# A two-sweep attention and FFN kernel: the second sweep's reloads move from GpSimd's DMA queue to SyncE's

**Profiler page.** One profiled execution on the slowest core, in us unless ns is written; L12 is line 12 of the kernel. 1 busy time (PEld: TensorE's weight loads), 2 busy tenths in 40 slices (PEclk: granted clock), 3 DMA queues, 4 the chain that ended last, 5 costly groups with the idle time before them and its releaser, 6 DMA issues.

```text
span 2128.1 us, 32514 instructions; the slowest of 8 cores (2092.9 to 2128.1 us)
## 1 busy us (share of the span) xinstructions
PE 1424.0 (67%) x10400; PEld 815.5 (38%) x10400; DVE 1229.4 (58%) x1968; ACT 744.0 (35%) x992; POOL 141.6 (7%) x177
## 2 busy tenths in 40 slices
PE   0068778687787787878869626565656575748485
PEld 0034434334334333343434313435353453627182
DVE  0076486684884856848757475545545362626354
ACT  0034232242242422423324124444444352626263
POOL 0001001001010010010101110000000000000000
PEclk9999889788997897979989758888878787979787
DMA  8721220320402204113021361505050404141221
GB/s 144 118 70 50 80 109 11 115 84 16 153 31 89 100 10 128 71 36 133 30 79 70 97 158 42 149 11 149 11 147 14 139 21 129 32 117 44 79 51 40
DMA packets 75229, 168.08 MB, mean 79 GB/s; under 512 B 38080, under 2 KB 38208, under 8 KB 69952
## 3 DMA queue, kind: packets, MB, share of 16 engines
q0 software_dynamic: 21200, 90.18, 15.5%
q1 hardware_dynamic: 53872, 75.81, 11.8%
HBM read 113.55 MB, written 67.11 MB: 85 GB/s over the span
## 4 chain that ended last, share of the span: by engine, by line
PE 43%; DMA 17%; DVE 17%; issue 12%; ACT 10%; DVEq 1%; POOL 0%; SPq 0%; ACTq 0%; POOLq 0%
PE PS L541 6%; DVE s_cv L282 6%; PE PS L598 5%; PE PS L569 5%; DMA s_q<-q_sp 4%; DMA s_vr<-vt_sp 4%; PE PS L908 3%; PE PS L1073 3%; PE PS L1076 3%; PE PS L957 3%; PE PS L960 3%; PE PS L628 3%; PE PS L912 3%; PE PS L467 2%; DMA s_wq<-wqkv 2%
## 5 line engine op out<-in xcount | busy, mean ns | idle before, releaser
L467 PE MATMUL PS<-s_xnfm,s_wq 128*128 128x512 bf16 x1536 | 376.3, 407 | 66.3 <-ACT s_vh L490 44.0
L282 DVE SCALAR_TENSOR_TENSOR s_cv<-s_vh,s_cw,s_cv 128x512 bf16<-128x512 bf16 x384 | 326.8, 851 | 43.7 <-DVE s_cv L282 4.1
L928 DVE RECIPROCAL s_rr<-PS 128x512 f32<-128x512 f32 x64 | 214.9, 3357 | 116.3 <-PE PS L912 116.2
L975 ACT ACTIVATE s_er<-PS,s_con 128x768 bf16<-128x768 f32 (+5 forms) x256 | 226.3, 887 | 153.4 <-PE PS L960 152.7
L467 PEld LDWEIGHTS PS<-s_xnfm,s_wq 128*128 128x128 bf16 x1536 | 156.4, 103 | 283.2 <-issue 127.4
L957 PE MATMUL PS<-s_q,s_kr 128*128 128x128 bf16 x1288 | 187.5, 231 | 106.6 <-DMA s_q<-q_sp 101.2
L960 PE MATMUL PS<-s_id,s_mlog 128*128 128x128 bf16 x1288 | 188.3, 232 | 0.0
L908 PE MATMUL PS<-s_er,s_vr 128*128 128x128 bf16 x1288 | 119.1, 225 | 100.6 <-ACT s_er L975 63.9
L957 PEld LDWEIGHTS PS<-s_q,s_kr 128*128 128x128 bf16 x1288 | 133.8, 104 | 112.3 <-issue 110.2
L393 PE MATMUL PS<-s_id,s_xnb 128*128 128x128 bf16 x256 | 29.4, 279 | 158.3 <-DVE s_st L379 125.4
L960 PEld LDWEIGHTS PS<-s_id,s_mlog 128*128 128x128 bf16 x1288 | 134.4, 104 | 0.0
(11 more groups left out here) (101 smaller groups left out, 1850.4 us busy)
## 6 DMA issues: line engine op xcount, KB each, us to landing
s_xa<-x SPq DMA_DIRECT2D x32, 512.0 KB, 4.3
s_xb<-x SPq DMA_DIRECT2D x32, 512.0 KB, 4.5
p_sp<-s_p POOLq DMA_DIRECT2D x32, 512.0 KB, 3.4
s_p<-p_sp POOLq DMA_DIRECT2D x32, 512.0 KB, 9.4
y<-s_p SPq DMA_DIRECT2D x32, 512.0 KB, 4.7
q_sp<-s_qk POOLq DMA_DIRECT2D x8, 1024.0 KB, 4.2
k_sp<-s_qk POOLq DMA_DIRECT2D x8, 1024.0 KB, 4.3
vt_sp<-s_vt POOLq DMA_DIRECT2D x8, 1024.0 KB, 9.1
```

The lines of the kernel that those rows point to most:

```text
L282: cinc(e.scalar_tensor_tensor(s1_cv[:, ch, :], src, s_cw[:, ch, j:j + 1], s1_cv[:, ch, :], ALU.mult, ALU.add))
L467: last = e.matmul(bank(bsel, 0, 512), s1_wq[:, kc, 128 * m:128 * (m + 1)], s1_xnfm[:, kc, 1:513], start=(kc == 0), stop=(kc == 7), skip_gr ...
L928: cinc(e.reciprocal(s2_rr[:, 512 * half:512 * half + 512], PS[:, 512 * (6 + half): 512 * (6 + half) + 512]))
L975: return e.activation(s2_er[:, eslot, 0:128 * n], src, AF.Exp, bias=s_con[:, 0:1], scale=s_con[:, 1:2])
```

**Starting point.**

| what | before |
|---|---|
| median time | 2131.36 us (2128.8 to 2133.92) |
| profiled execution: time, span of its slowest core | 2129.63 us, 2128.1 us |
| spans of the eight cores | 2092.9 to 2128.1 us |
| TensorE busy | 1424.0 us, 67% |
| VectorE busy | 1229.4 us, 58% |
| ScalarE busy | 744.0 us, 35% |
| bytes moved by hardware queue, by software queue | 75.81 MB, 90.18 MB |
| score matmuls (L957) waiting for the load of q | 101.2 us in 7 waits, the longest 15.3 us |
| load of q, issue to landing | 5.3 us the first, 12.2 us median, 12.7 us at most |
| load of the partial output, issue to landing | 9.4 us median, 21.3 us at most |

**Reference program.**

```python
xn = _layernorm(x, axis=-1)
x = x + (xn + _ripple(xn, Wqkv, Wo, conv_w)) + ffn(xn, W_r, W_k, W_v, mu_r, mu_k)

# _ripple
q, k, v = jnp.split(x @ Wqkv, 3, axis=-1)          # 8 heads of 128
# tele: softmax attention of position s to s, s-1, s-2, s-4, ..., s-4096
# conv: causal depthwise convolution of v, 7 taps
fq = jax.nn.elu(qh) + 1.0
fk = jax.nn.elu(kh) + 1.0
kv = jnp.einsum('bhsd,bhse->bhde', fk, vh)
z = jnp.einsum('bhsd,bhd->bhs', fq, fk.sum(2))
low = jnp.einsum('bhsd,bhde->bhse', fq, kv) / (z[..., None] + 1e-06)
return (tele + conv_h + low) @ Wo

# ffn, with x_prev = x shifted by one position
r = sigmoid((mu_r * x + (1 - mu_r) * x_prev) @ W_r.T)
k = (mu_k * x + (1 - mu_k) * x_prev) @ W_k.T
out = r * (square(relu(k)) @ W_v.T)
```

**Patch.** The loads of the convolution and of the partial output in the second sweep are issued by SyncE. They stand in SyncE's program behind the stage's load of q, and ahead of the first load of keys and values for the stage's second row. The waits of each load on an earlier load of the same semaphore go for the convolution and for the first two parts of the partial output; the other two parts keep theirs.

```diff
         else:
             cv2w.append(("dve", pas_last[NST - 1]))
             cv2w.append(("pe", qkv_pe[NST - 1]))
-        cv2w.append((cv2s, pl.val[cv2s]))
-        W("gpsimd",
+        W("sync",
           (lambda st, sl: lambda e: e.dma_start(out=s2_cv[:, sl, :, :], in_=cv_sp[st]))(st, sl),
           waits=cv2w, inc=cv2s, amt=16)
         cv2l[st] = (cv2s, pl.val[cv2s])
@@
                 wts.append(("d_cv", 16 * NST))
             if r >= 4:
                 wts.append((("d_y0", "d_y1", "d_y2", "d_y3")[rt], 16 * st))
-            wts.append((p2s, pl.val[p2s]))
-            W("gpsimd", (lambda st, rt: lambda e: e.dma_start(
+            if rt >= 2:
+                wts.append((p2s, pl.val[p2s]))
+            W("sync", (lambda st, rt: lambda e: e.dma_start(
                 out=s2_p[:, rt, :], in_=p_sp[st, :, rt, :]))(st, rt),
                 waits=wts, inc=p2s, amt=16)
             p2l[r] = (p2s, pl.val[p2s])
```

**Forecast.** The prediction took each stage boundary of the second sweep as bound by DMA, with TensorE waiting for q. 2131 - 30 + 5 = 2106 us, stated as 2109 us for gain lost to later keys; range 2086 to 2137 us.

**Outcome.** New time over old: 0.9921, so faster.

| what | before | after |
|---|---|---|
| median time | 2131.64 us (25 runs) | 2111.83 us (26 runs) |
| ratio to before | | 0.9921, 95% interval 0.9901 to 0.9942 |
| profiled execution: time, slowest span | 2129.63 us, 2128.1 us | 2106.7 us, 2105.1 us |
| score matmuls waiting for q, mean of the 8 cores | 92.1 us | 67.6 us |
| first score to first y store, mean of the 8 cores | 116.0 us | 125.0 us |

The kernel became 0.8% faster, about 17 us. Some runs of any version are several per cent slower, with the cores of a die at a lower granted clock: they are left out of the ratio but not out of the medians, which lie 19.8 us apart. The last three lines of the table are read from the waits and from the starts of the instructions on every core. They say that the seven later stages gained 25.3 us and that the first stage gave 9.0 us back: net 16.3 us.

What follows compares the result with a forecast made beforehand.

Steps and rivals of the forecast that it cites:

- The boundary is bound by the load of q.: Second sweep's stage boundaries: DMA-bound, TensorE idle 14.80 us until q lands; seven such waits make 101.2 us.
- Transfers of one queue are served in order: Seven later boundaries: two parts of the partial output queued behind q leave its way, saving 4.3 us each, 30 us.
- The price of the 1.05 MB, 246 GB/s,: At a stage boundary: moving 1.05 MB of partial output at 246 GB/s takes 4.3 us.
- The second row's keys and values land later but mostly fit the slack of 6 us.: Stage's second row: load lands near 1573 to 1577 us instead of 1574.1; scores done at 1580.56 us, about 6 us slack.
- In the first stage the same load stands behind the convolution's last spill, 5 us of loss.: First stage: second row's keys and values are issued behind the convolution's last spill; 5 us of loss allowed.
- The sum.: Whole kernel: 2131 - 30 + 5 = 2106 us, stated as 2109 us.
- The 3 us set aside: Whole kernel: 2106 raised to 2109 us, as part of the earlier q may be lost to the later keys.
- The strongest way to the other side: q gains nothing, sharing engines with loads behind it; keys and values 5 us late in eight stages: 2131 + 40 = 2171 us.

**Why the prediction was right, and where its terms were off.**

The main cause of the measured 0.8%: at each of the seven later stage boundaries of the second sweep, TensorE waits for q, and the reload of the partial output no longer shares the DMA engines with it. The wait fell from 92.1 to 67.6 us on the mean of the cores, and these stages from 781.3 to 756.0 us. With every load left on its old queue, and only the partial output made to wait until q had landed, the wait was 66.6 us and the stages took 756.7 us. So it is the order that pays; the queue and the engine that issues need not change. With the convolution's load moved alone the wait stayed at 89.7 us and the stages at 779.0 us.

- *The boundary is bound by the load of q.* Right: the stages gained 25.3 us where the wait for q shrank by 24.5 us, so all other work and waits of TensorE in them came out the same within 1 us.
- *Transfers of one queue are served in order, so 1.05 MB, two of the four parts of the partial output, leave q's way, 4.3 us for each of seven boundaries, 30 us.* The mechanism was right, the size was not: 24.5 us came, 3.5 us for each. At the boundary that was looked at, 4.21 MB moved until q had landed, and 3.76 MB after the change, of which the y stores and q are 3.15 MB; so loads issued behind q in the same queue overlapped with its end. The Trainium skill says so on the page "DMA: Bandwidth & Descriptors", section "Two DMAs through the same engine are not ordered": within one queue of one DMA engine, descriptors start in order but are pipelined. The 0.6 MB agree with that. But this overlap is not what made the gain smaller. With every reload held back until q had landed, only the 3.15 MB moved, and q landed 7.0 us after its issue on the mean of all cores and boundaries; in the changed kernel it was 7.1 us, and 10.6 us before. So both took the whole of the reloads out of q's way, and that is worth 3.5 us.
- *The price of the 1.05 MB, 246 GB/s,* is the term that was mis-sized. It was read from one stretch of the slowest core, where q took 12.28 us to land. On the mean of cores and boundaries, 4.31 MB moved in 14.6 us before the change, from the first y store until q had landed, which is 295 GB/s. By my estimate from these means, 1.05 MB are then 3.6 us, and seven times 25 us. Such a price per byte is no law here: with the first of the four parts of the partial output alone in flight beside q, and the others held back until q had landed, as many bytes moved until q had landed as in the changed kernel (3.67 and 3.68 MB), and q still took 9.5 to 10.0 us.
- *The second row's keys and values land later but mostly fit the slack of 6 us.* That they fit was right: in the later stages no score matmul, on any core, waited more than 0.4 us for keys or values. But both readings behind it were off. Before the change the values of that boundary landed at 1575.9 us and not at 1574.1 us, and they are needed where the scores of the second row start, at 1578.7 us, and not where they are done. So the slack was 2.8 us there, and 6.3 us on the mean of cores and boundaries. And the load did not come later: it landed 25.8 us after the first y store on that mean before, and 24.8 us after the change, as the keys took 6.4 us instead of 8.1 us to land. The slack left is 3.8 us on the mean and 0.3 us at the least, since the scores of the second row now start 3.5 us earlier after the first y store.
- *In the first stage the same load stands behind the convolution's last spill, 5 us of loss.* Right in kind, too small: the time from the first score to the first y store went from 116.0 to 125.0 us. The load had been issued 0.5 us after the first score and now went out after 46 us; the score matmuls of this stage waited 13.1 us for keys and values on the mean of the cores, where it had been 3.6 us. With these keys put ahead of the reloads in the first stage alone, on the same queue, the stage took 116.1 us, that wait was 3.2 us and the kernel took 2103.28 us. The cause of the loss is therefore shown: a load that was ready stood in an in-order queue behind loads that were not.
- *The sum.* The two misses went the same way, 30 for 24.5 and 5 for 9. The 3 us set aside for a part of the gain that is lost covered part of them, though not for the reason given, as the later keys took nothing. A gain of 22 us was forecast, and the ratio says 17 us. That 2109 us lies within 3 us of the measured median of 2111.83 us is in part luck, as the two medians happen to lie 19.8 us apart.
- *The strongest way to the other side, that q gains nothing and the keys come late in every stage,* did not come about: the wait for q fell by 24.5 us, and the keys came in time in the seven later stages.

**What to carry to other kernels.**

Where one transfer gates the next stage, look at what else is in flight while it lands, on every queue, and make the rest wait for its landing; one wait on the load of q, with all loads left on their queues, gave as much in the later stages as the move of the reloads to q's queue, and cost the first stage nothing (116.6 us against 116.0 us before). Before loads are moved into a queue that is issued in order, go through its first and last rounds as well as the steady one. A wait that is long satisfied in steady state can hold up a ready load by 46 us in the first round. The load of q itself may be such a load: from the third stage on it waits for work of two stages back alone, as q has two buffers, but in SyncE's program it stands behind the four y stores. TensorE still waits 67.6 us for it in the changed kernel, and no run issued it earlier.

**What the runs showed of the hardware.**

- How long q took went with the distance between neighbouring cores. Before the change, cores 0 and 1 reached their first y store 4.8 us apart and waited 104.5 and 101.2 us for q; cores 4 and 5 were 13 us apart and waited 83.3 and 88.2 us. In the two profiles with only the later parts behind q, the three pairs within 3 us of each other waited 94.7 to 96.9 us, and the five pairs further apart 76.4 to 83.8 us. One of these, cores 0 and 1 of the second profile, drifted from 7.6 us to 2.2 us apart, and q went from 7.1 and 8.5 us to 11.7 and 12.3 us. In the changed kernel, cores 0 and 1 were 2.7 us apart at first and waited 64.6 and 76.4 us. The Trainium skill, page "HBM Reference", section "Specifications (TRN2)", states that HBM is shared between pairs of cores and that the two share its bandwidth; the profiles agree with that. But the distances are counted from each core's own start, and no run set them on purpose, so it is a correlation here.
- The first part of the partial output, in flight just before q, does most of the harm. Among pairs at least 6 us apart the mean wait for q was 86.3 us before, 79.8 us with only the first part beside q, and 66.7 us in the changed kernel: the first part stands for 13 us of 20, in different executions. That is more than its half of the bytes, and why is open. The Trainium skill, page "DMA: Bandwidth & Descriptors", section "Queues, rings and completion order", states that each DMA engine goes round-robin between the queues that have work; that fits an earlier transfer of another queue slowing q, and says nothing on the uneven split.
- The granted clock was 0.50, the lower of the two levels, through the wait for q and for 9 us after the first score at the boundary that was looked at. Before, it was 0.50 from 1562.7 to 1572 us and 0.99 from 1572 to 1580 us; after, 0.51 from 1559.1 to 1568 us and 1.00 behind that. So the wait for q is followed by 9 us at 1.2 GHz, and the shorter wait didn't shorten them.
